# The prologue of a selective-scan and expert kernel reordered on every engine, with two buffers for turned W2

## What was changed

There are two buffers for turned W2 instead of one, expert e using buffer e % 2, and TensorE waits before it turns expert e until expert e-1's copies are made. TensorE's turn of xn's first half now stands ahead of the first product with Wo. The last tokens of the rows get a semaphore of their own, and the first expert's copy on VectorE goes ahead of their statistics. ScalarE normalises row 0 and copies its first half before it touches the last tokens. The turns, products, copies, expansions, W1 products, loads and stores are put in a new order on TensorE, VectorE, ScalarE and SyncE. SyncE no longer issues the store of expert 3 ahead of the expert index. ScalarE makes the first decay, then hidden part 3 and the Gelu of row 0, then copies expert 7 and makes the second decay; the copies of turned dx follow. The old ScalarE list is in the code above and cut here.

```diff
@@ -166,8 +166,8 @@
         w2_in = (w2o_sb, xres)
-        w2T_sb = hc[:, 0, :, :]
-        w2T = w2T_sb.rearrange("p a (j k f) -> p (a j) k f", k=DT, f=P)
+        w2T_sb = [hc[:, a, :, :] for a in range(2)]
+        w2T = [w2T_sb[a].rearrange("p a (j k f) -> p (a j) k f", k=DT, f=P) for a in range(2)]
         w2o_st = (og, zz)
...
@@ -180,7 +180,7 @@
...

-        s_wload, s_rload = sem("weights_loaded"), sem("router_loaded")
+        s_wload, s_rload, s_xl = sem("weights_loaded"), sem("router_loaded"), sem("last_tokens_loaded")
         s_ident0, s_ident, s_const, s_sel = (sem(n) for n in ("ident0", "ident_ready", "const_ready", "sel_ready"))
...
@@ -274,7 +274,7 @@
...
             sp.dma_start(wo_sb[:, :, :], wo.rearrange("(k p) n -> p k n", p=P)).then_inc(s_wo, 16)
-            sp.dma_start(xl[:, :], x[:, T - 1, :]).then_inc(s_rload, 16)
+            sp.dma_start(xl[:, :], x[:, T - 1, :]).then_inc(s_xl, 16)
             sp.dma_start(w2_in[1][:, :, :], w2_v[1]).then_inc(s_w2[1], 16)
...
@@ -364,29 +364,29 @@
...
             load_w2(2)
-            store_w2o(0)
             load_w2(3)
             load_x(1)
+            store_w2o(0)
+            move_bc(0, 0)
             store_w2o(1)
-            move_bc(0, 0)
-            load_w2(4)
-            store_w2o(2)
             for j in range(BRING - 1):
...
                 load_c(0, 0, j)
+            load_w2(4)
+            store_w2o(2)
             load_w2(5)
-            store_w2o(3)

...
             load_w1(0, expert_of(0))
+            store_w2o(3)
             load_w2(6)
+            store_w2o(4)
+            load_w2(7)
             sp.wait_ge(s_biasc, 5)
             sp.dma_start(bias_dram, bias_part[:, :, :]).then_inc(s_biasst, 16)
-            store_w2o(4)
-            load_w2(7)
             for e in range(5, NE):
...
@@ -670,60 +670,6 @@
...

-            act.wait_ge(s_const, 7)
-            normalise_scale(0)
-            act.wait_ge(s_rv, 2)
...
-            copy_dxT(0, 0)
-            copy_dxT(0, 1)
             def decay_of(row, par, s, to, k):
...
@@ -754,15 +700,69 @@
...

+            act.wait_ge(s_const, 7)
+            normalise_scale(0)
+            normalise(0)
+            copy_xnT(0, 0, 0)
+            act.wait_ge(s_rv, 2)
+            A(xl_ln[:, :], xl_mv[:, 1:2], ACT.Ln, bias=eps[0:NB, :]).then_inc(s_ra, 1)
+            act.wait_ge(s_ra, 1)
+            A(xl_rs[:, :], xl_ln[:, :], ACT.Exp, scale=-0.5).then_inc(s_ra, 1)
+            act.wait_ge(s_rv, 3)
+            A(xnl[:, :], xl[:, :], ACT.Identity, scale=xl_rs[:, :], bias=xl_shift[:, :]).then_inc(s_ra, 1)
+            copy_w2o(0, 0)
+            copy_w2o(0, 1)
+            copy_xnT(0, 0, 1)
+            copy_w2o(1, 0)
+            high_part(0)
+            copy_w2o(1, 1)
+
+            act.wait_ge(s_rp, 2)
+            A(hA[:, :], router_ps[:, 256:256 + NB], ACT.Gelu, bias=bp1_sb[:, :]).then_inc(s_ra, 1)
+            act.preload_act_table_set(exp_ln)
+            act.wait_ge(s_wload, 7 * 16)
+            A(rate[:, :, :, :].rearrange("p a k n -> p (a k n)"), alog[:, :, :, :].rearrange("p a k n -> p (a k n)"),
+              ACT.Exp).then_inc(s_aexp, 1)
+            copy_btok(0, 0)
+            copy_w2o(2, 0)
+            copy_w2o(2, 1)
+            absolute(0, 0, 0)
+            absolute(0, 0, 1)
+            copy_w2o(3, 0)
+            act.wait_ge(s_rv, 6)
+            A(lexp[:, :], router_ps[0:NB, 384:384 + NE], ACT.Exp, bias=lneg[:, :], accum_out=lsum[:, :]).then_inc(s_ra, 1)
+            exp_abs(0, 0)
+            absolute(0, 0, 2)
+            log_one_plus(0, 0)
+            copy_w2o(3, 1)
+            absolute(0, 0, 3)
+            square(0, 0)
+            ratio(0, 0)
+            copy_w2o(4, 0)
+            copy_w2o(4, 1)
+            exp_abs(0, 1)
+            copy_w2o(5, 0)
+            hidden(0, 0)
+            copy_w2o(5, 1)
+            log_one_plus(0, 1)
+            hidden(0, 1)
+            square(0, 1)
+            copy_w2o(6, 0)
+            hidden(0, 2)
+            ratio(0, 1)
+            copy_w2o(6, 1)
             act.wait_ge(s_rate, 1)
...
             make_decay(0, 0, 0)
-            for h in range(2):
-                copy_w2o(NE - 1, h)
+            hidden(0, 3)
+            gelu(0)
+            act.preload_act_table_set(exp_ln)
+            copy_w2o(7, 0)
+            copy_w2o(7, 1)
             act.wait_ge(s_w2oc, 2 * NE)
             make_decay(0, 0, 1)
-            gelu(0)
-            act.preload_act_table_set(exp_ln)
+            copy_dxT(0, 0)
+            copy_dxT(0, 1)

...
@@ -874,7 +874,7 @@
...
                     dve.wait_ge(s_w2T, 2 * e + h + 1)
-                    V.tensor_copy(w2T_sb[:, h, :], w2T_ps[h]).then_inc(s_w2Tc, 1)
+                    V.tensor_copy(w2T_sb[e % 2][:, h, :], w2T_ps[h]).then_inc(s_w2Tc, 1)

...
@@ -884,11 +884,11 @@
...
             V.tensor_tensor(dtw_low[:, :, :, :], dtw_sum, dtw_high[:, :, :, :], ALU.subtract).then_inc(s_wev, 1)
-            dve.wait_ge(s_rload, 5 * 16)
+            copy_w2T(0)
+            dve.wait_ge(s_xl, 16)
             V.bn_stats(xl_stats[:, :], xl[:, :]).then_inc(s_rv, 1)
...
             V.bn_aggr(xl_mv[:, :], xl_stats[:, :]).then_inc(s_rv, 1)
-            copy_w2T(0)
             dve.wait_ge(s_ra, 2)
...
@@ -900,8 +900,8 @@
...
             V.tensor_copy(xlT[:, :, :], router_ps[:, 0:DT * NB].rearrange("p (k b) -> p k b", k=DT)).then_inc(s_rv, 1)
+            low_part(0)
             copy_w2T(2)
-            low_part(0)
             dve.wait_ge(s_aexp, 1)
...
@@ -909,12 +909,11 @@
...
                 V.tensor_scalar(dskip_diag[:, k, :], ident[:, :], dsum[:, k:k + 1], None, ALU.mult).then_inc(s_diag, 1)
-            copy_w2T(3)
-
             dve.wait_ge(s_rp, 3)
...
             V.tensor_scalar(lneg[:, :], lmax[:, 0:1], -1.0, None, ALU.mult).then_inc(s_rv, 1)
+            copy_w2T(3)
             dve.wait_ge(s_ra, 5)
...
@@ -924,6 +923,7 @@
...
             copy_w2T(4)
+            copy_w2T(5)
             dve.wait_ge(s_bias, 1)
...
@@ -935,7 +935,7 @@
...
             V.tensor_copy(bias_part[:, 2, :], bias_rest2[:, :]).then_inc(s_biasc, 1)
-            for e in range(5, NE):
+            for e in range(6, NE):
                 copy_w2T(e)
...
@@ -1104,6 +1104,7 @@
...
                 pe.wait_ge(s_w2[e % 2], e // 2 * 16 + 16)
+                wait(pe, s_w2Tc, 2 * e)
                 for h in range(2):
...
@@ -1117,7 +1118,7 @@
...
                     for k in range(DT):
-                        ins = M(w2o_ps[e % 2][h][:, j * D:(j + 1) * D], w2T[:, 2 * h + j, k, :], wo_sb[:, k, :],
+                        ins = M(w2o_ps[e % 2][h][:, j * D:(j + 1) * D], w2T[e % 2][:, 2 * h + j, k, :], wo_sb[:, k, :],
                                 start=(k == 0), stop=(k == DT - 1))
...
@@ -1132,31 +1133,30 @@
...
             turn_w2(0)
+            pe.wait_ge(s_wev, 3)
+            transpose_xn(0, 0)
+            turn_w2(1)
             pe.wait_ge(s_wo, 16)
...
             times_wo(0, 1)
-            pe.wait_ge(s_wev, 3)
-            transpose_xn(0, 0)
-            turn_w2(1)
-            times_wo(1, 0)
             transpose_xn(0, 1)
...
             ins.then_inc(s_rp, 1)
-            times_wo(1, 1)
+            times_wo(1, 0)
             project(0, 0, 0)
             project(0, 0, 1)
-
-            pe.wait_ge(s_rload, 5 * 16)
+            pe.wait_ge(s_rload, 4 * 16)
             pe.wait_ge(s_rv, 4)
...
             ins.then_inc(s_rp, 1)
+            times_wo(1, 1)
             turn_w2(2)
+            turn_b(0)
             times_wo(2, 0)
             times_wo(2, 1)
-            turn_b(0)
             pe.wait_ge(s_sel, 1)
...
@@ -1167,34 +1167,37 @@
...
             times_wo(3, 0)
+            expand_delta(0, 0, 2)
             times_wo(3, 1)
-            expand_delta(0, 0, 2)
+            expand_delta(0, 0, 3)
             turn_w2(4)
             times_wo(4, 0)
-            expand_delta(0, 0, 3)
             times_wo(4, 1)
+            turn_w2(5)
             pe.wait_ge(s_ra, 5)
...
             M(bias_ps[0:NE, 0:D], ones_row[:, 0:NE], bo_row[:, :], start=False, stop=True).then_inc(s_bias, 1)
-            for j in range(FT):
-                ffn_in(0, 0, j, 0)
-                ffn_in(0, 0, j, 1)
-                if j == 1:
-                    turn_w2(5)
-                    times_wo(5, 0)
-                if j == 2:
-                    times_wo(5, 1)
-                    turn_w2(6)
+            times_wo(5, 0)
+            for k in range(DT):
+                ffn_in(0, 0, 0, k)
+            times_wo(5, 1)
+            turn_w2(6)
+            for k in range(DT):
+                ffn_in(0, 0, 1, k)
             times_wo(6, 0)
-            turn_dx(0, 0, False)
+            for k in range(DT):
+                ffn_in(0, 0, 2, k)
             times_wo(6, 1)
-            turn_dx(0, 1, False)
             turn_w2(7)
+            for k in range(DT):
+                ffn_in(0, 0, 3, k)
             times_wo(7, 0)
             times_wo(7, 1)
+            turn_dx(0, 0, False)
+            turn_dx(0, 1, False)

...
```

## The program it belongs to

```python
def selective_scan(x, x_proj_w, dt_proj_w, dt_proj_b, A_log, Dp):
    dbc = einsum('bld,nd->bln', x, x_proj_w)
    delta, Bm, Cm = split(dbc, [32, 48], axis=-1)
    delta = softplus(einsum('blr,dr->bld', delta, dt_proj_w) + dt_proj_b)
    deltaA = exp(delta[..., None] * -exp(A_log))
    BX = delta[..., None] * Bm[:, :, None, :] * x[..., None]
    hs = scan(h = deltaA * h + BX)            # along the 512 tokens
    return einsum('blds,bls->bld', hs, Cm) + Dp * x

def ffn(h, Wp1, bp1, Wp2, bp2, W1, b1, W2, b2, Wo, bo):
    sel = argmax(softmax(gelu(h[:, -1, :] @ Wp1 + bp1) @ Wp2 + bp2))   # 8 experts
    mid = gelu(h @ W1[sel] + b1[sel])                                  # 256 -> 512
    return h + 0.3 * ((mid @ W2[sel] + b2[sel]) @ Wo + bo)             # 512 -> 256

xn = layernorm(x)
s = selective_scan(xn, ...) + reversed(selective_scan(reversed(xn), ...))
out = x + s * silu(ffn(xn, ...))
```

## Where the time went without the edit

| | |
|---|---|
| median of 3 runs | 3227.8 us |
| the profiled execution, time / span | 3226.65 us / 3224.9 us |
| DVE (VectorE) busy | 3075.3 us, 95% |
| POOL (GpSimd) busy | 3009.2 us, 93% |
| ACT (ScalarE) busy | 2924.0 us, 91% |
| PE (TensorE) busy | 2521.8 us, 78% |

### Profiler output for the unedited kernel

The page is one execution under the profiler, slowest core; times in us unless marked ns, Lnnn a source line. Parts: engine busy times, 40 slices in busy tenths (PEclk is TensorE's granted clock), DMA queues, the critical chain, the costliest instruction groups (busy, mean ns, idle before and its releaser), DMA issues. The chain is left out here.

```text
span 3224.9 us, 49367 instructions
## 1 busy us (share of the span) xinstructions
PE 2521.8 (78%) x15766; PEld 2012.3 (62%) x15766; DVE 3075.3 (95%) x2027; ACT 2924.0 (91%) x5498; POOL 3009.2 (93%) x1422
## 2 busy tenths in 40 slices
PE   7778778877777787788777788877787787787776
PEld 5666656666666666566666566665666665666665
DVE  3899999999999999999999999999999999999999
ACT  4899999999999999999999999999999999999985
POOL 2899999999999999999999999999999999999997
PEclk9999999899899989999998999899999989998998
DMA  5443344433344433344433444433444333444331
GB/s 161 143 123 118 107 129 127 137 121 118 104 130 135 128 119 119 109 133 133 127 114 109 130 127 136 120 120 104 129 134 132 115 118 110 133 133 126 111 118 53
DMA packets 273367, 394.19 MB, mean 122 GB/s; under 512 B 45003, under 2 KB 119508, under 8 KB 273108
## 3 DMA queue, kind: packets, MB, share of 16 engines
q1 hardware_dynamic: 273108, 391.03, 40.0%
HBM read 348.98 MB, written 25.18 MB: 116 GB/s over the span
## 5 line engine op out<-in xcount | busy, mean ns | idle before, releaser
L476 POOL TENSOR_TENSOR bx<-dx,b_sb 128x1024 f32<-128x1024 f32 x608 | 1439.5, 2384 | 21.9 <-DVE hs L868 21.0
L868 DVE TENSOR_TENSOR_SCAN hs<-decay,bx 128x1024 f32<-128x1024 f32 x608 | 1384.1, 2281 | 45.1 <-issue 35.8
L1100 PE MATMUL y<-ident,hc 128*128 128x128 f32 x8192 | 1111.0, 286 | 37.5 <-DVE hc L843 37.1
L1100 PEld LDWEIGHTS y<-ident,hc 128*128 128x128 f32 x8192 | 991.4, 148 | 146.2 <-DVE hc L843 95.5
L464 POOL TENSOR_TENSOR hc<-hs,c_sb 128x1024 f32<-128x1024 f32 x448 | 1057.4, 2371 | 15.9 <-DVE hs L868 15.6
L868 DVE TENSOR_TENSOR_SCAN hs<-decay_sb,decay 128x1024 f32<-128x1024 f32 x416 | 936.5, 2270 | 16.3 <-ACT decay_sb L731 12.4
L731 ACT ACTIVATE decay<-delta,rate 128x511 f32<-128x511 f32 (+1 forms) x1216 | 785.5, 683 | 55.3 <-DVE hs L868 53.9
L587 ACT ACTIVATE dxb<-dxT,btok 128x256 f32<-128x256 f32 x1664 | 706.5, 500 | 0.0
L843 DVE TENSOR_TENSOR hc<-hs,c 128x1024 f32<-128x1024 f32 x576 | 689.6, 1197 | 3.0 <-PE c L1083 1.6
L1075 PE MATMUL decay<-ident,dxb 128*128 128x128 f32 x3328 | 450.8, 280 | 244.6 <-DVE hs L868 223.4
L1075 PEld LDWEIGHTS decay<-ident,dxb 128*128 128x128 f32 x3328 | 375.3, 143 | 374.8 <-issue 306.9
(11 more groups left out here) (126 smaller groups left out, 2192.5 us busy)
## 6 DMA issues: line engine op xcount, KB each, us to landing
b_sb<-b_scratch SPq DMA_DIRECT2D x608, 256.0 KB, 3.2
c_sb<-b_scratch SPq DMA_DIRECT2D x448, 256.0 KB, 3.5
xin<-in_L_attn_x_dram SPq DMA_DIRECT2D x32, 512.0 KB, 6.0
w_sb<-in_L_ffn_W_dram SPq DMA_DIRECT2D x32, 512.0 KB, 3.5
w2o_sb<-w2o_scratch SPq DMA_DIRECT2D x32, 512.0 KB
xres<-in_L_attn_x_dram SPq DMA_DIRECT2D x32, 512.0 KB, 5.3
out_dram<-og SPq DMA_DIRECT2D x32, 512.0 KB, 4.3
dbc<-high SPq DMA_DIRECT2D x64, 128.0 KB, 2.3
```

Source lines behind the costliest of these rows:

```text
L476: nc.gpsimd.tensor_tensor(bx[:, i % RING, :, :], dx[:, g, :, :], b_sb[:, i % BRING, :].unsqueeze(1).broadcast_to([P, DT, T]), ALU.mult).th ...
L868: V.tensor_tensor_scan(hs[:, s % HSLOTS, :, :].rearrange("p k t -> p (k t)")[:, u], factor.rearrange("p k t -> p (k t)")[:, u], data.rearr ...
L1100: ins = M(yps[:, c, k * P:(k + 1) * P], hc[:, s % RING, k, c * P:(c + 1) * P], ident[:, :], start=False, stop=(s == ADDED[-1]), is_transpo ...
```

## Forecast, written ahead of the run

VectorE, near full from the third scan on, passes on savings from a prologue bound by TensorE's ordered work and waits. Terms summed to 13 us at scan 0 and about 11.5 us at scan 2, giving 3216.5 us, range 3211.5 to 3222.5.

## Measured

Run time stayed within half a per cent, down by 0.29%.

The kernel took 3218.14 us (median of 8 runs, 3216.4 to 3218.66) against 3227.37 us before (8 runs): 9.2 us less. The ratio is 0.9971, with a 95% interval of 0.996 to 0.9982. The profiled execution has a span of 3215.1 us.

The account below looks back on a forecast made before the run.

Parts of the forecast that it names:

- What is saved in the prologue passes to the end: From the third scan on: VectorE is near full (95% of the span), so prologue savings reach the end one for one.
- The wait of 5.12 us for W1 goes: TensorE in the prologue: its 5.12 us wait for W1 and its bias goes, estimated to return 5 us.
- the index read ahead of a store is what returns the 5 us: SyncE: the index read moves ahead of the store that waited for expert 3's copies, estimated to return 5 us.
- The first copy of turned W2 gives about 2.5 us: VectorE: this copy goes ahead of the last tokens' statistics, ending TensorE's 2.72 us wait, for about 2.5 us.
- the second buffer takes out short waits: Prologue: the second buffer and later turns of dx take some 3 us of copies and short waits out of line.
- Expert 4's W2 is now loaded behind eight loads of B and C: Load order: W2 of experts 4 and 5 comes after these loads, perhaps costing TensorE about 3 us, within the estimate.
- the sum of 13 us for scan 0: Prologue: the summed gain at the start of the first scan, which stood at 78.86 us before.
- The Gelu out of the way of decay 2: ScalarE: the Gelu (1.91 us and two table loads) leaves the place between decays 1 and 2, while expert 7's products run.
- scan 1 would gain less than scan 0: VectorE's scan 1: decay 1 now waits for the Gelu and expert 7, so it gains less; no size given.
- Decay 0 ahead of the dx copies and TensorE with 2.5 us less to do before it: Before decay 0: later dx turns take copies out of the line, and TensorE has about 2.5 us less to do.
- The copies and short waits that were put at 3 us: Prologue: some 3 us leave the line through the second buffer and later turns of dx.

## Review

### Why the prediction was right in sum and wrong in some of its parts

**The outcome.** The forecast was 3216.5 us, 11.3 us less than the 3227.8 known then, with 3211.5 to 3222.5 as its range; the kernel took 3218.14 us, 9.2 us less (ratio 0.9971, interval 0.996 to 0.9982). The scans of row 0 and their decays are counted from 0; the bias sum is the short run of matmuls that carries b2 through Wo. The main cause is the new order of the late prologue, from the bias sum on: W1 products alternate with the experts' products, so TensorE has work while it waits for W1, and the first decay stands ahead of the dx copies. With that half alone put into the kernel before, the kernel took 3219.58 us against 3225.23 us beside it, and row 0's second gate input came 8.2 us earlier in the trace, of 9.0 us for the whole change. The early half alone (two buffers, LayerNorm first, loads and index in the new order) took 3220.81 us, with the gate input 3.8 us earlier; both halves take from the same wait for W1, so the gains don't add up.

That the sum came so near is in part luck. TensorE's rows split the 11.1 us at scan 0 into 5.12 for the wait for W1, 1.87 for the low clock behind it, 2.48 for work that now stands behind the last product of expert 6, 1.65 on ScalarE and 0.58 for small waits, less 0.56 that the early part lost. The forecast had at least 2.5 us of gain in the early part and nothing for the clock; the two misses partly cancel.

**What is saved in the prologue passes to the end: right, with a small loss.** Scan 0 starts 11.1 us earlier, scan 2 10.4 us, the second gate input 9.0 us, and the span is 9.8 us shorter. The loss between scan 2 and the gate input comes with the late order: these two starts lie 18.2 us apart in the three kernels with the old late order, and 18.7 to 20.1 in the five with the new one. Why, the traces show only in part: TensorE's second turn of dx waited 4.46 us for ScalarE's dx copy, which now stands behind decay 1, and TensorE had no idle time from 80 to 90 us. No run isolated it.

**The wait of 5.12 us for W1 goes: right; that the index read ahead of a store is what returns the 5 us: wrong.** W1 can be loaded only when SyncE has read the chosen expert's index. That read alone, moved ahead in the kernel before, left 4.20 us of the wait, and the kernel took 3224.32 us against 3225.19 us, no measurable gain. With the store put back ahead of the read in the new kernel, TensorE still had no wait at W1 (3214.19 us, ratio 0.9967 against 0.9971). Two other things each take most or all of it. Work moved ahead of the W1 product does: with the late half alone and the index read where it was, the wait was 1.99 us. So does the early half alone, where the wait was gone too: W1 was issued 3.7 us earlier, and TensorE came 1.9 us later because it had been held at expert 4's W2. In the new kernel the index is computed at 36 instead of 40 us and read 8.6 us earlier, but W1 is issued only 5.0 us earlier: the read takes 8.3 us to land instead of 4.7, with the loads of B and C, two of W2 and a store all issued in the 6.3 us ahead of it. The Trainium skill, page DMA: Bandwidth & Descriptors, section on queues, rings and completion order, says that each DMA engine consumes the descriptors of a ring in ring order. By that rule a read of 128 bytes waits for what was queued ahead of it; the traces agree, with 4.7 us for the same read when one store was issued in the 3 us ahead of it, and 7.0 and 8.3 us when it came right behind the loads of B, C and W2.

**The low clock that goes with the wait: left out.** The first W1 product took 3.75 us after the wait of 5.12 us and takes 1.88 us without it. That is 1.87 us more of gain than the wait shows, which the sum did not name.

**The first copy of turned W2 gives about 2.5 us, and the second buffer takes out short waits: right on TensorE, but nothing of it was left at the bias sum.** The wait of 2.72 us and three of 0.35 us went. But the bias sum ends at 51.15 us against 49.55, with one turn (1.04 us) more done: 0.6 us behind. All that the early part had won, some 5.4 us, was lost at expert 4. No run has the copy or the buffer by itself.

**Expert 4's W2 is now loaded behind eight loads of B and C, which "may cost TensorE about 3 us; that is within the estimate": the term that was mis-sized.** TensorE waited 3.47 us for that W2, and the matmuls behind it ran at a low clock: 1.97 us for eight that take 1.04, 5.24 us for sixteen that take 3.72. Together 5.9 us (3.47 + 0.93 + 1.52). The wait itself was near the 3 us named, but the clock behind it brought the cost to 5.9, and the sum of 13 us for scan 0 took nothing off for it; 11.1 were measured. With that one load put ahead of the others, the kernel took 3211.13 us, 14.1 us under the kernel before beside it, and scan 0 started at 62.08 instead of 67.73 us.

**The Gelu out of the way of decay 2: right by the trace.** Put back behind decay 1, it let scan 1 start 1.7 us earlier and scan 2 3.1 us later; the second gate input came 2.6 us later, of which 0.6 us were there at scan 0. The times (0.9974 against 0.9971) don't resolve it. That scan 1 would gain less than scan 0 was right too: 8.0 against 11.1 us.

**Decay 0 ahead of the dx copies and TensorE with 2.5 us less to do before it: right.** The last W1 product and a turn of dx, 2.48 us in the rows of before, now stand behind; between the last product of expert 6 and decay 0 lie 0.7 us instead of 2.4. The copies and short waits that were put at 3 us come to about that: 1.65 us here, 0.58 in the other waits of the late part and three of 0.35 in the early part.

### What to carry to other kernels

Fill a wait that sets a prologue with work that is due anyway before shortening the supply: moving a turn and half a product in front took 3 us of a wait of 5 us and the low clock after it, while reading the index earlier took 1 us. When loads are reordered, list for each its bytes, what is queued ahead of it and when its consumer comes; here 2 MB put ahead of one weight load took back 5 us. For a small change at the front of a long kernel, compare the start of one instruction behind the prologue in the traces, and first find out how much it scatters between executions of the same order (1.3 us here); the times scatter by as much as the effects.

### What the runs showed of the hardware

A wait of TensorE can cost more than its length. After 3.47 us the granted clock of 40 to 50 us was 0.67, after 4.81 us (the store ahead of the index) 0.57 in the same window, and matmuls there took about twice their time (1.97 us for eight against 1.04), which is 1.2 instead of 2.4 GHz; after waits of 0.81 and 1.99 us the windows show 1.00. After the 4.20 us wait for W1 the clock stayed low through two products (3.75 and 3.78 us), after 5.12 us only through one (3.75, then 1.98). Behind a wait of 4.46 us for the second dx copy the four matmuls of the turn took 0.65 us in the new kernel, and behind 4.45 us 1.12 us in the kernel with the store put back. So the same wait does not always cost the same. The Trainium skill, page TensorE: Matmul & The Clock Gate, Part 1, has the gate at half or full rate by how busy the engine has been, and calls the ramp run-variable; these rows agree. The start of the kernel varies as well: the sixteen matmuls of expert 0 took 4.51 us in the new kernel and 3.94, 4.01 and 4.99 us in three others with the same order up to there, though the granted clock of 10 to 20 us reads 1.00 in all four. At the start the matmuls' own durations say more than that column.

A read of 128 bytes took 4.7 and 5.0 us to land in the two kernels that read the index as before, and 7.0 to 8.7 us in the six others, where more had been issued just ahead of it. And a VectorE cast of 8 x 256 out of SBUF took 2.44 us when it fell among GpSimd's back-to-back products, against 0.38 us before, when it fell at the end of one (GpSimd's product ended at 50.71 us, the cast at 50.86):

```profile
52.09 2.44 DVE L933 CAST bias_part<-dxb 8x256 bf16<-8x256 f32 x1
```

The two instructions ahead of it, which read PSUM, took 0.41 us in both. No run tested what makes it long. It matters because expert 6's copy stands behind these casts; TensorE waited 0.94 us for it.
